# Products with C shared out anew over three engines, with softplus in PSUM and both silus in one row

## The diff under test

GpSimd makes three of 16 products with C (n = 2, 8, 14) and ScalarE five (1, 4, 7, 10, 13); VectorE keeps eight, but other ones. GpSimd runs five units ahead. Softplus takes |v| and exp(-|v|) in place in the PSUM bank; the bank is freed by VectorE's product (`loss`), which reads it there; `spw` has a half of its own for each half of the channels. The second half's `soft` and `loss` move from the first steps of a batch to the last ones of the batch before. silu(z) moves from step 16 to step 17, behind silu(u), with one load of the exp/ln table behind both. TensorE turns the states of ScalarE's units before it fills the next row of C.

```diff
@@ -10,13 +10,13 @@
 KB = DM // P
 RING = 10
 SB = 2
-LEAD = 4
+LEAD = 5
 LAG = 2
 LAG_LONG = 4
 UPH = DS
 UPB = 2 * UPH
-POOL_C = (2, 6, 10, 14)
-ACT_C = (1, 5, 9, 13)
+POOL_C = (2, 8, 14)
+ACT_C = (1, 4, 7, 10, 13)
 NT = NB * LB
 EPS = 1e-5
@@ -79,8 +79,7 @@
         bc_rows = sb("bc_rows", [C_HI + DS, L])
         CT = sb("CT", [P, 2, LB, DS])
         xdbl = sb("xdbl", [XR, 2, L], f32r)
-        spy = sb("spy", [P, 2 * L])
-        spw = sb("spw", [P, 2 * L])
+        spw = sb("spw", [P, 2, 2 * L])
         bB = sb("bB", [P, 4, 2, L])
         bC = sb("bC", [P, 4, L])
         ring = sb("ring", [P, RING, 2 * L])
@@ -179,6 +178,10 @@
         SIGN = (1.0, -1.0)
+
+        def loss_at(b, i):
+
+            return [(freed[k % 2], nth(k)) for k in (USE[f"DT{2 * i}.{b}"], USE[f"DT{2 * i + 1}.{b}"])]
         delta_ready = [sem(f"delta_ready{i}") for i in range(2)]
         loss_added, last_added = sem("loss_added"), sem("last_added")
@@ -192,15 +195,15 @@
         NTH_POOL = {q: j for j, q in enumerate(ON_POOL)}
-        LOGITS_AT = {2 * UPB + 3: 0, 3 * UPB + 3: 1, 3 * UPB + 24: 2}
+        LOGITS_AT = {2 * UPB + 3: 0, 3 * UPB + 3: 1, 3 * UPB + 25: 2}
         C_USES = []
         for q in UNIT:
+            if q - 1 in ON_ACT:
+                C_USES += [("T", q - 1, 0), ("T", q - 1, 1)]
             if q not in NTH_POOL and q not in ON_ACT:
                 C_USES.append(q)
             if q in LOGITS_AT:
                 C_USES.append(("LG", LOGITS_AT[q]))
-            if q - 1 in ON_ACT:
-                C_USES += [("T", q - 1, 0), ("T", q - 1, 1)]
         C_USES.append(("LG", NB - 1))
         C_USE = {c: j for j, c in enumerate(C_USES)}
         BY_ACT = [c for c in C_USES if isinstance(c, tuple) and c[0] == "T"]
@@ -340,19 +343,21 @@
                 g_.tensor_tensor(states, states, C, ALU.mult).then_inc(hc_pool, 1)
             def add_loss_by_dma(b):
-                pool.wait_ge(soft_loss, b * 2 + 2)
-                pool.wait_ge(relu_done, b * 2 + 2)
+                for done, n in loss_at(b, 1):
+                    pool.wait_ge(done, n)
+                pool.wait_ge(relu_done, b * 4 + 4)
                 g_.dma_start(db(b, 2 * L, 2 * L), dub(b, 2 * L, 2 * L), accum_op=ALU.add).then_inc(loss_added, 16)
             def add_ln_by_dma(b):
                 pool.wait_ge(loss_added, 16 * (b + 1))
                 pool.wait_ge(soft_ln, b * 2 + 2)
-                g_.dma_start(db(b, 2 * L, 2 * L), spw[:, :], accum_op=ALU.add).then_inc(delta_ready[1], 16)
+                g_.dma_start(db(b, 2 * L, 2 * L), spw[:, 1, :], accum_op=ALU.add).then_inc(delta_ready[1], 16)
             def sub_loss(b):
                 i = 0
-                pool.wait_ge(soft_loss, b * 2 + i + 1)
-                pool.wait_ge(relu_done, b * 2 + i + 1)
+                for done, n in loss_at(b, i):
+                    pool.wait_ge(done, n)
+                pool.wait_ge(relu_done, b * 4 + 2)
                 d = db(b, i * 2 * L, 2 * L)
                 g_.tensor_tensor(d, d, dub(b, i * 2 * L, 2 * L), ALU.subtract).then_inc(soft_sub, 1)
@@ -386,7 +391,7 @@
-                    if s == 4 and b == 0:
+                    if s == LEAD and b == 0:
                         rstd_1()
                     if s == 8 and b > 0:
@@ -492,59 +497,42 @@
                     act.wait_ge(bcs_out, 32 * b)
                 a_.activation(bc_rows[:, :], bank(k)[0:C_HI + DS, :], ACT.Copy).then_inc(x_parts, 1)
-            def dt_half(b, i):
-                g = 2 * b + i
-                if g > 0:
-                    act.wait_ge(soft_loss, g)
-                if b > 1:
-                    act.wait_ge(du_ready, g - 3)
+            def dt_relu(b, i):
+                if i == 1 and b > 1:
+                    act.wait_ge(du_ready, 2 * b - 2)
+                if i == 0 and b > 1:
+                    act.wait_ge(du_ready, 2 * b - 3)
                 for e in range(2):
                     eb = 2 * i + e
                     k = USE[f"DT{eb}.{b}"]
                     act.wait_ge(filled[k % 2], nth(k))
-                    a_.activation(spy[:, e * L:(e + 1) * L], bank(k)[:, :], ACT.Abs, bias=dtb[:, eb:eb + 1]).then_inc(abs_part, 1)
-                act.wait_ge(abs_part, 2 * g + 2)
-                act.sem_inc(abs_done, 1)
-
-            def dt_relu(b, i):
+                    a_.activation(db(b, eb * L, L), bank(k)[:, :], ACT.Relu, bias=dtb[:, eb:eb + 1]).then_inc(relu_done, 1)
+
+            def dt_abs(b, i):
                 for e in range(2):
                     eb = 2 * i + e
                     k = USE[f"DT{eb}.{b}"]
-                    a_.activation(db(b, eb * L, L), bank(k)[:, :], ACT.Relu, bias=dtb[:, eb:eb + 1]).then_inc(freed[k % 2], 1)
+                    act.wait_ge(relu_done, 4 * b + eb + 1)
+                    a_.activation(bank(k)[:, :], bank(k)[:, :], ACT.Abs, bias=dtb[:, eb:eb + 1]).then_inc(abs_part, 1)
+
+            def soft(b, i):
                 for e in range(2):
-                    k = USE[f"DT{2 * i + e}.{b}"]
-                    act.wait_ge(freed[k % 2], nth(k))
-                act.sem_inc(relu_done, 1)
-
...
+                    eb = 2 * i + e
+                    k = USE[f"DT{eb}.{b}"]
+                    act.wait_ge(abs_part, 4 * b + eb + 1)
+                    a_.activation(bank(k)[:, :], bank(k)[:, :], ACT.Exp, scale=-1.0).then_inc(soft_y, 1)
+                if b > 0:
+                    act.wait_ge(*delta_at(b - 1, i))
                 for e in range(2):
...
-            def soft(b, i):
-                g = 2 * b + i
-                act.wait_ge(abs_done, g + 1)
-                a_.activation(spy[:, :], spy[:, :], ACT.Exp, scale=-1.0).then_inc(soft_y, 1)
-                act.wait_ge(soft_y, g + 1)
-                if g > 0:
-                    act.wait_ge(*delta_at((g - 1) // 2, (g - 1) % 2))
-                a_.activation(spw[:, :], spy[:, :], ACT.Copy, scale=SIGN[i], bias=SIGN[i]).then_inc(soft_w, 1)
+                    eb = 2 * i + e
+                    k = USE[f"DT{eb}.{b}"]
+                    act.wait_ge(soft_y, 4 * b + eb + 1)
+                    a_.activation(spw[:, i, e * L:(e + 1) * L], bank(k)[:, :], ACT.Copy, scale=SIGN[i], bias=SIGN[i]).then_inc(soft_w, 1)
             def soft_log(b, i):
-                act.wait_ge(soft_loss, 2 * b + i + 1)
-                a_.activation(spw[:, :], spw[:, :], ACT.Ln, scale=SIGN[i]).then_inc(soft_ln, 1)
+                for done, n in loss_at(b, i):
+                    act.wait_ge(done, n)
+                a_.activation(spw[:, i, :], spw[:, i, :], ACT.Ln, scale=SIGN[i]).then_inc(soft_ln, 1)
             def xln(b):
                 act.wait_ge(rstd2_ok, b + 1)
@@ -591,12 +579,12 @@
                 last = a_.activation(diagD[:, eb, :], ident[:, :], ACT.Identity, scale=Dp[:, eb:eb + 1])
             last.then_inc(diag_ok, 1)
             x_dbl(0)
-            dt_abs_first()
+            dt_relu(0, 0)
+            dt_abs(0, 0)
             soft(0, 0)
-            dt_relu_first()
             soft_log(0, 0)
-            dt_half(0, 1)
             dt_relu(0, 1)
+            dt_abs(0, 1)
             act.wait_ge(consts_ok, 1)
             for b in range(NB):
                 nxt, rest = b + 1 < NB, b > 0
@@ -607,9 +595,9 @@
                     if b * UPB + s - 3 in ON_ACT:
                         times_c(b * UPB + s - 3, 1)
                     if s == 0 and not rest:
+                        soft(0, 1)
+                    if s == 2 and not rest:
                         columns_c(0)
-                    if s == 1:
-                        soft(b, 1)
                     if s == 3 and nxt:
                         ctx_T(b + 1)
                     if s == 7 and rest:
@@ -636,11 +624,9 @@
                     if s == 15 and nxt:
                         tap(b + 1, 2)
                         tap(b + 1, 3)
-                    if s == 16 and nxt:
-                        silu_z(b + 1)
-                        exp_ln_set()
                     if s == 17 and nxt:
                         silu_u(b + 1)
+                        silu_z(b + 1)
                         exp_ln_set()
                     if s == 19 and rest:
                         gate_T(b - 1, 0)
@@ -650,16 +636,17 @@
                     if s == 23 and nxt:
                         columns_c(b + 1)
                     if s == 24 and nxt:
-                        dt_half(b + 1, 0)
+                        dt_relu(b + 1, 0)
+                        dt_abs(b + 1, 0)
                     if s == 25 and nxt:
                         soft(b + 1, 0)
-                        dt_relu(b + 1, 0)
                     if s == 27 and nxt:
                         soft_log(b + 1, 0)
                     if s == 28 and nxt:
-                        dt_half(b + 1, 1)
+                        dt_relu(b + 1, 1)
+                        dt_abs(b + 1, 1)
                     if s == 29 and nxt:
-                        dt_relu(b + 1, 1)
+                        soft(b + 1, 1)
                     if s == (31 if nxt else 22) and rest:
```

(37 more changed lines are left out.)

## What the kernel has to compute

```
# 4 batches of 512 positions, 512 channels e, 16 states n
x  = in_proj_w @ ctx;  u = silu(causal_conv4(x) + conv_b)
dt, B, C = split(x_proj_w @ u)
delta = softplus(dt_proj_w @ dt + dt_proj_b)
state[e,n] = state[e,n] * exp(delta[e] * A[e,n]) + delta[e]*u[e] * B[n]    # along the positions
y[e] = sum_n state[e,n] * C[n] + D[e]*u[e]
x1 = x + (y * silu(layernorm(x)))^T
out = x1 + top2_of_8_experts(layernorm(x1))
```

## Baseline

| What | Value |
|---|---|
| Median of 3 runs | 1237.97 us (1237.49 to 1238.49) |
| The profiled execution | 1239.04 us, span 1237.3 us |
| Stretch 60 to 480 us (most of the four batches): DVE busy | 121.09 + 128.86 + 129.30 = 379.25 of 420 us |
| the same: POOL busy | 128.15 + 129.12 + 129.62 = 386.89 us |
| the same: ACT busy | 96.13 + 99.17 + 99.01 = 294.31 us |
| the same: PE busy | 93.80 + 104.43 + 103.12 = 301.35 us |
| granted TensorE clock, in the three thirds of it | 0.88, 0.83, 0.82 |

### Its profile

The page is one execution under the profiler, slowest core; times in us unless marked ns, Lnnn a source line. Parts: engine busy times, 40 slices in busy tenths (PEclk is TensorE's granted clock), DMA queues, the critical chain, the costliest instruction groups (busy, mean ns, idle before and its releaser), DMA issues.

```text
span 1237.3 us, 19478 instructions
## 1 busy us (share of the span) xinstructions
PE 1058.4 (86%) x4968; PEld 821.1 (66%) x4968; DVE 731.5 (59%) x809; ACT 547.5 (44%) x811; POOL 614.4 (50%) x462
## 2 busy tenths in 40 slices
PE   6556767678767867759999999999999999999996
PEld 3334444446445656648888888888888888888885
DVE  4988898899989999684244442432433425324321
ACT  4777666876687575432142322322323314213210
POOL 0697899889988999440222221222222223213311
PEclk9687898788878788859999999999999999999999
DMA  7352336433553455095143342531431435215311
GB/s 201 133 149 86 105 103 152 156 96 101 136 169 89 110 135 147 17 324 187 52 170 108 108 148 78 178 114 42 170 111 43 171 110 186 103 41 186 106 39 35
DMA packets 71014, 151.37 MB, mean 122 GB/s; under 512 B 10510, under 2 KB 16654, under 8 KB 70976
## 3 DMA queue, kind: packets, MB, share of 16 engines
q1 hardware_dynamic: 54688, 114.11, 27.9%
q0 software_dynamic: 13968, 36.45, 10.9%
q10 hardware_dynamic: 2320, 0.36, 0.3%
HBM read 312.64 MB, written 18.35 MB: 268 GB/s over the span
## 4 chain that ended last, share of the span: by engine, by line
PE 54%; DVE 1%; DMA 1%; issue 1%; POOL 0%; ACT 0%; POOLq 0%; DVEq 0%
PE hp L1716 11%; PE hp L1718 11%; PE hp L1717 11%; PE yp L1718 5%; PE yp L1717 5%; PE yp L1716 5%; PE tp L1773 3%; PE xp L1710 1%; PE hp L1728 0%; DMA work<-xln_dram,index 0%; PE hp L1701 0%; PE hp L1732 0%; PE hp L1736 0%; DMA work<-out_dram,acc_index 0%; DMA out_dram<-work,out_index 0%
## 5 line engine op out<-in xcount | busy, mean ns | idle before, releaser
L331 POOL TENSOR_TENSOR ring<-du,bB 128x1024 f32<-128x1024 f32 x128 | 311.6, 2510 | 41.0 <-DVE du L772 40.0
L682 DVE TENSOR_TENSOR_SCAN ring<-dA,ring 128x512 f32<-128x512 f32 x256 | 295.6, 1205 | 31.9 <-ACT dA L428 29.3
L1716 PE MATMUL hp<-w_hi,xT_hi 128*128 128x512 f32 x576 | 230.4, 400 | 0.1
L1717 PE MATMUL hp<-w_lo,xT_hi 128*128 128x512 f32 x576 | 227.5, 395 | 0.0
L1718 PE MATMUL hp<-w_hi,xT_lo 128*128 128x512 f32 x576 | 227.5, 395 | 0.0
L428 ACT ACTIVATE dA<-delta,Acol 128x512 f32<-128x512 f32 x256 | 173.6, 691 | 120.3 <-DVE ring L682 118.4
L1339 POOL DMA_INDIRECT out_dram<-work,out_index x37 | 37.4, 1010 | 379.0 <-DVE work L1628 372.4
L1642 DVE TENSOR_TENSOR work<-hp,work 128x512 f32<-128x512 f32 x74 | 51.1, 691 | 232.5 <-PE hp L1718 223.3
L1608 DVE TENSOR_TENSOR w_lo<-stage,w_hi 128x2048 fp32r<-128x2048 f32 x48 | 109.0, 2288 | 39.1 <-ACT w_hi L1390 38.8
L1718 PEld LDWEIGHTS hp<-w_hi,xT_lo 128*128 128x128 f32 x576 | 108.1, 188 | 26.1
L1429 ACT CAST iT_hi<-tp 128x512 fp32r<-128x512 f32 x74 | 39.8, 590 | 192.7 <-PE tp L1773 192.7
(11 more groups left out here) (222 smaller groups left out, 1493.0 us busy)
## 6 DMA issues: line engine op xcount, KB each, us to landing
stage<-in_L_ffn_w_kernel_dram SPq DMA_DIRECT2D x156, 1024.0 KB
stage<-in_L_ffn_wo_kernel_dram SPq DMA_DIRECT2D x76, 1024.0 KB
bB<-bcs SPq DMA_DIRECT2D x64, 512.0 KB, 3.7
bC<-bcs SPq DMA_DIRECT2D x32, 256.0 KB, 4.5
xall<-in_x_dram SPq DMA_DIRECT2D x1, 4096.0 KB, 14.9
xln_dram<-xlnb SPq DMA_DIRECT2D x4, 1024.0 KB, 6.5
out_dram<-xall SPq DMA_DIRECT2D x4, 1024.0 KB, 8.4
xall<-g POOLq DMA_DIRECT2D x7, 512.0 KB, 5.6
```

Source lines behind the costliest of these rows:

```text
L331: g_.tensor_tensor(ring[:, q % RING, :].rearrange("p (e l) -> p e l", e=2), dub(b, h * 2 * L, 2 * L).rearrange("p (e l) -> p e l", e=2), B ...
L682: v_.tensor_tensor_scan(o, dA[r % SB][:, :], o, 0.0, ALU.mult, ALU.add).then_inc(scan_done, 1)
L1716: t_.matmul(bank[:, :], a_hi[:, k, :], b_hi[:, b, :], start=(start and k == ks[0]), stop=False)
L1717: t_.matmul(bank[:, :], a_hi[:, k, :], b_lo[:, b, :], start=False, stop=False)
```

## Expected

VectorE was taken to set the pace, through its own work and stalls. Savings of 8, 5, 2 and 2 us against costs of 8, 4 and 2 us summed to -3 us, giving 1235 us, range 1220 to 1250.

## Measured

The kernel now needs 0.51% more time.

The changed kernel took 1245.49 us, the median of 20 runs (1242.39 to 1247.83), against 1239.14 us before in the same comparison (20 runs, 1236.03 to 1247.42). The ratio is 1.0051, 95% interval 1.0040 to 1.0062: slower by about 6 us, within the stated range, but on the other side of the forecast. The profiled execution took 1245.19 us with a span of 1243.5 us.

The account below looks back on a forecast made before the run.

Parts of the forecast that it names:

- Eight more products on ScalarE leave less slack, +2 us: On ScalarE: eight more products with C leave it less slack, costing +2 us.
- VectorE sets the pace, and relief of GpSimd alone brings little: Where the change acts: VectorE paces; taking about 20 us from GpSimd and a five-unit lead alone move the end little.
- The softplus product from PSUM saves 8 us of VectorE: On VectorE: two PSUM halves replace a 2.61 us SBUF product, saving about 1.1 us in each of seven or eight, -8 us.
- The statistics of the second norm no longer wait for GpSimd's DMA, which comes earlier, -5 us: Second norm: statistics waited 1.65 us for GpSimd's accumulating DMA; GpSimd reaches it earlier, -5 us in three batches.
- One silu block instead of two, -2 us: Silu blocks that stalled the scans: one block with one pair of table loads fewer gives perhaps -2 us.
- Logits no longer sit before a VectorE product, -2 us: TensorE's logits: they no longer come before a VectorE product, saving 2 us.
- The heavier tail of a batch on ScalarE and the banks held longer, +12 us: Batch tails: softplus work in steps 24 to 29 costs ScalarE +8 us; TensorE waiting for PSUM banks at step 29, +4 us.
- terms for softplus and silus: Softplus product from PSUM -8 us, one silu block -2 us, heavier batch tail and longer-held banks +12 us.
- terms for the new shares: Earlier accumulating DMA -5 us, logits out of VectorE's way -2 us, less slack on ScalarE +2 us.
- The rival, 1248 us: Two exponential buffers: longer ScalarE or TensorE blocks stall VectorE about 6 us per boundary and half; chance of slower 0.36.

## Review

### Why the prediction was wrong

The forecast was 1235 us, 3 us less than before; measured were 1245.49 us against 1239.14, ratio 1.0051. That the measured time lies inside the range of 1220 to 1250 us is owed to the width of the range and not to the sum. The main cause of the loss is the new assignment of the products with C to states (GpSimd 2, 8, 14; ScalarE 1, 4, 7, 10, 13). With the assignment alone put back, the rest of the change took 1238.78 us, ratio 0.9999 to the kernel before (0.9987 to 1.0010). What carries it is VectorE's wait for its next row of C, which TensorE spreads into one of two PSUM banks: 7.0 us before, 16.8 after, 9.8 with the assignment back. The same two banks take the turned states of ScalarE's units, a half in each: TensorE transposes them there (a turn), and ScalarE empties the banks with its products.

- *Eight more products on ScalarE leave less slack, +2 us.* This is the step that failed. It was priced as a little less slack on ScalarE. The price lies in the order in which the two PSUM banks are used: a turn takes both banks, the row for the next VectorE state can only be made when ScalarE has emptied one, and ScalarE comes to it after the next exponentials. With four states each, GpSimd's unit followed every ScalarE unit and needed no row. With five and three, the units of states 5 and 11 follow a turn and need one at once, and those of states 6 and 12 need the other bank. At these four states VectorE waited 12.5 of the 16.8 us; with the assignment back all 9.8 us stand at states 3 and 4. In the place of +2 us the sum should have had about +7 us: the waits for a row are 16.8 us with the new assignment and 9.8 us without, and the medians are 6.7 us apart. That the places of the states and not their number make the price is read from the traces; no run has five states for ScalarE in other places.
- *VectorE sets the pace, and relief of GpSimd alone brings little.* Right, as far as the traces show: GpSimd's busy time fell by 21.3 us, and its waits for VectorE's scans and for a free slot of the ring rose from 37.9 us to 34.8 + 28.3 = 63.1 us. A lead of four instead of five, with all the rest of the change, left the time the same (1.0047 against 1.0051).
- *The softplus product from PSUM saves 8 us of VectorE.* Right in size: fourteen halves at 0.677 us, 8.9 us in all, against 16.9 us for seven whole ones. Wrong as a gain at the end. Softplus and silus alone, with all the rest as before, measured 1.0006: VectorE's busy time fell by 7.7 us, its waits for exponentials rose from 29.3 to 39.0 us, and those for a row of C from 7.0 to 10.1 us. From SBUF the product was slow beside GpSimd's work: in the kernel before, the one at 37 us of the span, while GpSimd was idle, took 1.21 us, less than two halves from PSUM (1.35 us), and those beside GpSimd's 128x1024 products took 1.66 to 3.39 us. The Trainium skill, page "SBUF — State Buffer", section "Who interferes with whom", says that a VectorE instruction with two SBUF inputs contends with a GpSimd instruction that reads SBUF, and one with at most one SBUF input, outside the two-port modes, does not. The traces agree with it: the product from SBUF took 2.41 us on average before and 3.32 us with only the new shares, lead and order, the halves from PSUM 0.68 us in all the runs that have them.
- *The statistics of the second norm no longer wait for GpSimd's DMA, which comes earlier, -5 us.* Right for the wait: 5.6 us before, none after. It needs no one part of the change: the wait was none with the new assignment and a lead of four, 0.8 us with the old assignment and a lead of five, and 3.1 us with both as before (softplus and silus changed in all three). As a gain at the end it does not show, since VectorE waits elsewhere instead.
- *One silu block instead of two, -2 us.* Not borne out: in each of three batches stalls of 1.53 and 2.39 us became one of 4.40 us, and taking the two apart again moved the time by less than the interval. The longer block stalled VectorE about 0.5 us a batch more than the two, with a pair of table loads fewer.
- *Logits no longer sit before a VectorE product, -2 us.* Wrong: the wait moved on. After the logits of the first batch ScalarE got its turned states 1.92 us late and VectorE the next row 1.69 us late; before, the wait there was 1.72 us.
- *The heavier tail of a batch on ScalarE and the banks held longer, +12 us.* About right where it stands alone: with only softplus and silus changed, the waits for exponentials and for a row grew by 9.7 + 3.1 = 12.8 us, some 1.5 us of it in the joined silu block. TensorE did wait for the banks, 20.8 us for VectorE's softplus product in that run. In the whole change the waits for exponentials grew by 7.6 us.

Put together, the terms for softplus and silus (-8, -2, +12) came to +2 us, and that part alone measured 1.0006 (0.9995 to 1.0017), near it. The terms for the new shares (-5, -2, +2) came to -5 us, and there the medians with and without the new assignment are 6.7 us apart the other way.

The rival, 1248 us, named the two exponential buffers as the way to a slower time: every longer block of ScalarE or TensorE becomes a stall of VectorE. The measured time came near it by another way. Those waits rose to 36.9 us, but with the assignment put back they were 35.1 us, and 5.3 us more in two stalls put down to GpSimd, and that kernel was not slower than the one before. Its price does not come out either: 6 us for each half of three boundaries would be 36 us, not the 10 us that lie between 1238 and 1248.

### What to carry to other kernels

Before giving a third engine more of a shared job, write down for each unit which buffer it takes, who empties it, and who needs it next. In this kernel, with two buffers, the pacing engine waited 7.0 to 10.1 us for its rows as long as a unit that needs none followed each unit that takes both, and 14.7 to 18.5 us where that did not hold and the turn came ahead of the row. Look at the cadence as much as at the busy shares. When an engine already waits for the pacing one, work taken from it need not shorten anything, and the engine that takes the work over may stand in the pacing one's way.

### What had not been expected

Putting TensorE's row ahead of the turn, as it was before, was expected to mend the change and made it 1282.16 us. The second half of the turn then waited for VectorE's product in the same bank (82.8 us in 30 waits), and TensorE, in order, held up everything behind it. With the old states these two lines of order change nothing in TensorE's list, as no row and no turn fall into one step. Also unexpected: the old softplus product of VectorE, with the same instruction and shapes, took 3.32 us instead of 2.41 us on average when only the shares, the lead and the order were changed, and up to 4.97 us beside GpSimd's products. Which of these changes did that stays open.
